# An edge-attention layer with expert networks: one gather table, expert chunks dealt over the rounds, bias added in PSUM

## What was changed

- One table of 24 values a node (values, source score, destination score) serves both gathers; the destination's upper bound is computed again in each round from the gathered score, so a gathered destination row has 24 values and not 8. The second table write goes.
- Chunk 0 and half of chunk 1 run ahead of the rounds; the other half of chunk 1 in round 0; chunks 2 and 3 in round 1; half a chunk in each round of the next four pairs. Two exponentials for the own and the last node's weight move behind the first round's exponential. The floor on the number of rounds stays as it was.
- The expert products no longer have a bias matmul, and the bias is not split into three bf16 parts. In the closing block TensorE puts x into the banks (with an identity) and adds combine weights times a block-diagonal of bias rows, which ScalarE builds; VectorE starts its last sums from the banks.
- The bias (32 transfers) and the norm's constants are loaded at the layer's start. In the closing block the scale by 1/deviation and beta's sum act on the head sums, not on the full width.

```diff
-EDGE_TOP, EDGE_MIX = 8, 4
+EDGE_TOP, EDGE_MIX = 8, 5
...
-                    p.did(dve.tensor_scalar(pairs_f[:, 0:1], most[:, 0:1], 7.0, 2.0 * EDGE_TOP * (EDGE_MIX + 1), ALU.add,
+                    p.did(dve.tensor_scalar(pairs_f[:, 0:1], most[:, 0:1], 7.0, 2.0 * EDGE_TOP * EDGE_MIX, ALU.add,
...
-            sp.dma_start(B2, b2.rearrange("e d -> (e d)").unsqueeze(0).to_broadcast([PARTS, E * D])
-                         ).then_inc(w_in, 16)
             sp.dma_start(keys[:], keys_dram).then_inc(keys_in, 16)
+            for t in range(T):
+                sp.dma_start(B2[E * t:E * (t + 1), :], b2).then_inc(norm_in, 16)
+            for i, a in enumerate((b_gat, gamma, beta)):
+                sp.dma_start(norm[:, i, :], a.unsqueeze(0).to_broadcast([P, HE])).then_inc(norm_in, 16)
...
+        def experts_on_pe(pe, q, experts=range(E)):
+            def project(e):
+                pe.wait_ge(activated, U * q + (e + 1) * HV)
+                wait_past(pe, y_moved, E * q + e - 1)
+                for i in range(CT):
+                    at = kit.bank[2 + e % 2][:, i * P:(i + 1) * P]
+                    for v in range(HV):
+                        last = pe.matmul(at, hs[:, (e * HV + v) % HS, i * P:(i + 1) * P], W2[:, e * HV + v, :],
+                                         start=(v == 0), stop=(v == HV - 1))
+                last.then_inc(projected, 1)
+            for n in range(HV * experts[0], HV * (experts[-1] + 1)):
+                wait_past(pe, activated, U * q + n - len(hidden_bank) + 1)
+                e, v = n // HV, n % HV
+                pe.matmul(hidden_bank[n % 4][:], W1[:, e, v * P:(v + 1) * P], xnT[:, bass.ds(CT * q, CT), :],
+                          start=True, stop=True).then_inc(hidden, 1)
+                if e > experts[0] and n % HV == HV - 1:
+                    project(e - 1)
+            project(experts[-1])
...
-                sp.dma_start(src_table.rearrange("(p t) c -> p t c", p=P), rows[:]).then_inc(table_out, 16)
-                sp.wait_ge(steps, S_DSTROW)
-                sp.dma_start(dst_table.rearrange("(p t) c -> p t c", p=P), dstrow[:]).then_inc(table_out, 16)
-                sp.wait_ge(table_out, 32)
-                sp.dma_start(lastrow[:], src_table[N - 1:N, :].to_broadcast([P, CAT])).then_inc(last_in, 16)
+                sp.dma_start(table.rearrange("(p t) c -> p t c", p=P), rows[:]).then_inc(table_out, 16)
+                sp.wait_ge(table_out, 16)
+                sp.dma_start(lastrow[:], table[N - 1:N, :].to_broadcast([P, CAT])).then_inc(last_in, 16)
...
-                pe.wait_ge(w_in, 64)
-                pe.wait_ge(b2_steps, B2_SPLIT)
+                pe.wait_ge(w_in, 48)
+                pe.wait_ge(consts_made, CONSTS)
...
-                            last = pe.matmul(at, ones[:], B2_part[:, e * D:(e + 1) * D], start=False, stop=True)
...
-                experts_chunk(0)
-                with pe.Fori(1, EARLY) as q:
-                    experts_chunk(q)
+                experts_on_pe(pe, 0)
+                experts_on_pe(pe, 1, halves[0])
                 pairs = read_pairs(pe)
                 def pair(k, mixed):
                     for par in par_:
                         if isinstance(k, int) and par == 0:
-                            experts_chunk(EARLY)
-                        if mixed:
-                            experts_chunk(EARLY + 1 + k, halves[par])
+                            experts_on_pe(pe, 1, halves[1])
+                        elif isinstance(k, int):
+                            experts_on_pe(pe, 2)
+                            experts_on_pe(pe, 3)
+                        elif mixed:
+                            experts_on_pe(pe, k + 3, halves[par])
...
-                        act.wait_ge(scored, 3 * (2 * k + par) + 3)
-                        act.activation(wt[:], e2[:], ACT.Exp).then_inc(weighed, 1)
+                        act.wait_ge(scored, 4 * (2 * k + par) + 4)
+                        act.activation(wt[:], below[:], ACT.Exp).then_inc(weighed, 1)
                         if isinstance(k, int) and par == 0:
-                            experts_chunk(EARLY)
-                        if mixed:
-                            experts_chunk(EARLY + 1 + k, halves[par])
+                            for w, ready in ((w_own, S_OWN), (w_last, S_LAST)):
+                                act.wait_ge(steps, ready)
+                                act.activation(w[:], w[:], ACT.Exp).then_inc(act_done, 1)
+                        if isinstance(k, int) and par == 0:
+                            experts_on_act(act, 1, halves[1])
+                        elif isinstance(k, int):
+                            experts_on_act(act, 2)
+                            experts_on_act(act, 3)
+                        elif mixed:
+                            experts_on_act(act, k + 3, halves[par])
...
-                            for out, table, index in ((from_src, src_table, src_i), (from_dst, dst_table, dst_i)):
+                            for out, index in ((from_src, src_i), (from_dst, dst_i)):
...
-                pool.wait_ge(table_out, 32)
+                pool.wait_ge(table_out, 16)
...
-                split = Steps(dve, b2_steps)
-                split.did(dve.memset(ones[:], 1.0))
-                split.did(dve.memset(zero[:], 0.0))
...
+                dve.memset(zero[:], 0.0).then_inc(consts_made, 1)
...
-                s.did(dve.tensor_copy(dstrow[:, :, 0:H], a_dst))
-                assert s.count == S_DSTROW
...
-                    dve.tensor_tensor(e1[:], fs[:, :, HE:SRC], fd[:, :, 0:H], ALU.add).then_inc(scored, 1)
-                    dve.wait_ge(scored, 3 * r + 1)
+                    dve.tensor_tensor(e1[:, :, 0, :], fs[:, :, HE:SRC], fd[:, :, SRC:CAT], ALU.add).then_inc(scored, 1)
+                    dve.tensor_tensor(e1[:, :, 1, :], fd[:, :, SRC:CAT], aall[:].unsqueeze(1).to_broadcast([P, TOP, H]),
+                                      ALU.add).then_inc(scored, 1)
+                    dve.wait_ge(scored, 4 * r + 2)
                     dve.scalar_tensor_tensor(out=e2[:], in0=e1[:], scalar=SLOPE, in1=e1[:], op0=ALU.mult,
                                              op1=ALU.max).then_inc(scored, 1)
-                    dve.wait_ge(scored, 3 * r + 2)
-                    dve.tensor_tensor(e2[:], e2[:], fd[:, :, H:DST], ALU.subtract).then_inc(scored, 1)
+                    dve.wait_ge(scored, 4 * r + 3)
+                    dve.tensor_tensor(below[:], e2[:, :, 0, :], e2[:, :, 1, :], ALU.subtract).then_inc(scored, 1)
...
+            @block.tensor
+            def _(pe):
+                def put_x(b):
+                    pe.matmul(base_bank[b][:], kit.ident[:], kit.x[:, BT * b:BT * (b + 1), :], start=True, stop=False,
+                              skip_group_check=True).then_inc(x_in_bank, 1)
+                for b in range(BLOCKS - 2):
+                    put_x(b)
+                pe.wait_ge(s_steps, S_ACC)
+                put_x(BLOCKS - 2)
+                pe.wait_ge(s_steps, S_COMB)
+                pe.transpose(base_bank[BLOCKS - 1][:, 0:P], comb.rearrange("p t e -> p (t e)"), kit.ident[:]
+                             ).then_inc(comb_turned, 1)
+                pe.wait_ge(combT_moved, 1)
+                for b in range(BLOCKS):
+                    if b == BLOCKS - 1:
+                        put_x(b)
+                    pe.wait_ge(bias_rows, BT * (b + 1))
+                    pe.wait_ge(x_in_bank, b + 1)
+                    pe.matmul(base_bank[b][:], combT, bias_of[:, BT * b:BT * (b + 1), :], start=False, stop=True,
+                              skip_group_check=True).then_inc(based, 1)
...
+                act.wait_ge(comb_turned, 1)
+                act.copy(combT, base_bank[BLOCKS - 1][:, 0:P]).then_inc(combT_moved, 1)
+                bias_rows_of(range(BIAS_PARTS[1], BIAS_PARTS[2]))
...
-                dve.wait_ge(s_act, 1)
+                step(dve.tensor_tensor(centred, centred, per_node(1), ALU.mult))
+                step(dve.tensor_reduce(score_h, centred.rearrange("p t (h e) -> p t e h", h=H), AX.X, ALU.add))
+                dve.wait_ge(s_act, 2)
                 step(dve.reciprocal(rstd[:], sd[:]))
-                step(dve.tensor_tensor(centred, centred, wide(rstd[:]), ALU.mult))
-                step(dve.tensor_tensor(centred, centred, per_node(1), ALU.mult))
-                step(dve.tensor_tensor(centred, centred, per_node(2), ALU.add))
-                step(dve.memset(score, -3e38))
-                step(dve.tensor_reduce(score[:, :, 0:EX], centred.rearrange("p t (h e) -> p t e h", h=H), AX.X,
-                                       ALU.add))
+                step(dve.tensor_tensor(score_h, score_h, rstd[:].unsqueeze(2).to_broadcast([P, T, EX]), ALU.mult))
+                step(dve.tensor_tensor(score[:, :, 0:EX], score_h, beta_sum.unsqueeze(1).to_broadcast([P, T, EX]), ALU.add))
...
-                                             in1=xt, op0=ALU.mult, op1=ALU.add).then_inc(added, 1)
```

(142 more changed lines are left out.)

1 line of the change is left out of this document (removed).

## What the kernel has to compute

```python
x = x + _L0_gnn_ref(_layernorm(x, axis=-1), adj, ...)
x = x + _L0_ffn_ref(_layernorm(x, axis=-1)[None], ...)[0]
x = x + _L1_gnn_ref(_layernorm(x, axis=-1), ..., adj)
x = x + _L1_ffn_ref(_layernorm(x, axis=-1)[None], ..., edge_index)[0]
# _L1_ffn_ref, with x its normalised input:
h = (x_flat @ W_gat).reshape(M, HEADS, NUM_EXPERTS)          # 4 heads, 4 experts
a_src = (h * att_src).sum(-1)
a_dst = (h * att_dst).sum(-1)
e = leaky_relu(a_src[src] + a_dst[dst], negative_slope=0.2)
e_max = segment_max(e, dst)
ee = exp(e - e_max[dst])
denom = segment_sum(ee, dst)
alpha = ee / (denom[dst] + 1e-16)
agg = segment_sum(h[src] * alpha[:, :, None], dst) + b_gat
scores = _layernorm(agg, ln_gamma, ln_beta).reshape(M, HEADS, NUM_EXPERTS).mean(1)
topk_s, topk_i = top_k(scores, TOP_K)                         # TOP_K = 2
w = softmax(topk_s, axis=-1)
for ei in range(NUM_EXPERTS):
    g = where(topk_i == ei, w, 0.0).sum(-1)
    hh = gelu(x @ W1[ei] + b1[ei], approximate=False)
    out = out + g[..., None] * (hh @ W2[ei] + b2[ei])
```

## The kernel as it stood

| what | value |
|---|---|
| median of three runs | 2108.91 us |
| the profiled execution | 2100.9 us, its span 2099.1 us |
| PE busy | 1775.0 us (85%) |
| DVE busy | 1701.5 us (81%) |
| ACT busy | 1069.6 us (51%) |
| POOL busy | 218.9 us (10%) |
| granted TensorE clock, mean | 0.917 |

### One profiled run, no edit

The page is one execution under the profiler, slowest core; times in us unless marked ns, Lnnn a source line. Parts: engine busy times, 40 slices in busy tenths (PEclk is TensorE's granted clock), DMA queues, the critical chain, the costliest instruction groups (busy, mean ns, idle before and its releaser), DMA issues. The chain is left out here.

```text
span 2099.1 us, 42551 instructions
## 1 busy us (share of the span) xinstructions
PE 1775.0 (85%) x17707; PEld 1303.7 (62%) x17707; DVE 1701.5 (81%) x4148; ACT 1069.6 (51%) x1163; POOL 218.9 (10%) x235
## 2 busy tenths in 40 slices
PE   2699999995899974399989998999899759999750
PEld 2466666665688864277767776777677546666430
DVE  6888889985999958788998999888989860676658
ACT  5433334323211115688878887888788434432100
POOL 0000000000000000000000000000000014377750
PEclk8799999995899997699999999999999959999875
DMA  4666667721000000500030003000000020000111
GB/s 85 150 147 146 159 150 167 170 79 41 11 22 22 12 7 3 180 32 22 22 101 22 22 22 101 22 32 22 21 22 22 1 73 5 4 7 6 7 4 41
DMA packets 63054, 114.54 MB, mean 55 GB/s; under 512 B 16459, under 2 KB 41107, under 8 KB 56598
## 3 DMA queue, kind: packets, MB, share of 16 engines
q0 software_dynamic: 10752, 35.14, 10.5%
q1 hardware_dynamic: 49814, 60.00, 8.9%
q10 hardware_dynamic: 2304, 16.78, 1.9%
HBM read 119.59 MB, written 25.85 MB: 69 GB/s over the span
## 5 line engine op out<-in xcount | busy, mean ns | idle before, releaser
L1198 ACT ACTIVATE ha_pos_act<-ha_p,t_steep_c 128x1024 fp8e4<-128x1024 f32 x608 | 670.9, 1143 | 119.0 <-PE bank L1328 115.9
L1328 PEld LDWEIGHTS bank<-t_VH,ha_pos_act 128*128 128x128 fp8e4 x4864 | 282.7, 98 | 167.0 <-DVE ha_pos_act L1221 69.5
L1328 PE MATMUL bank<-t_VH,ha_pos_act 128*128 128x102 bf16 x4864 | 322.1, 209 | 63.4 <-DVE ha_pos_act L1221 63.4
L1314 PE MATMUL bank<-t_VH,ha_adjT 128*128 128x408 bf16 x1024 | 363.1, 355 | 0.0
L1314 PE MATMUL bank<-t_VX,ha_adjT 128*128 128x408 bf16 x1024 | 344.9, 337 | 0.0
L667 PE MATMUL bank<-t_V,da_pos 128*128 128x387 bf16 x1024 | 336.7, 329 | 5.0 <-DVE da_neg L495 5.0
L667 PE MATMUL bank<-t_V,da_neg 128*128 128x387 bf16 x1024 | 337.9, 330 | 0.0
L1210 DVE TENSOR_SCALAR ha_pos_dve<-ha_p,t_neg_c 128x1024 fp8e4<-128x1024 f32 x416 | 311.5, 749 | 4.8 <-DMA ha_p<-p_rows 4.8
L1221 DVE TENSOR_TENSOR ha_pos_act<-ha_pos_act,ha_adjT 128x256 int32<-128x256 int32 x608 | 253.4, 421 | 2.4 <-DMA ha_adjT<-adjT_dram 2.4
L1328 PEld LDWEIGHTS bank<-t_VH,ha_pos_dve 128*128 128x128 fp8e4 x3328 | 189.8, 97 | 86.6 <-DVE ha_pos_dve L1221 27.5
L1328 PE MATMUL bank<-t_VH,ha_pos_dve 128*128 128x102 bf16 x3328 | 219.6, 209 | 19.7 <-DVE ha_pos_dve L1221 19.7
(11 more groups left out here) (300 smaller groups left out, 2400.1 us busy)
## 6 DMA issues: line engine op xcount, KB each, us to landing
t_rows<-in_adj POOLq DMA_DIRECT2D x32, 1024.0 KB, 10.9
adjT_dram<-da_adjT ACTq DMA_DIRECT2D x16, 1024.0 KB, 11.4
ha_p<-p_rows SPq DMA_DIRECT2D x32, 512.0 KB, 3.6
ha_adjT<-adjT_dram SPq DMA_DIRECT2D x64, 256.0 KB, 6.5
digits_dram<-da_digits SPq DMA_DIRECT2D x8, 512.0 KB, 4.1
ffn_digits<-digits_dram SPq DMA_DIRECT2D x8, 512.0 KB, 4.3
x_tiles<-in_x SPq DMA_DIRECT2D x4, 512.0 KB, 6.3
da_srow<-s_row SPq DMA_DIRECT2D x16, 128.0 KB, 9.7
```

The source lines that it names most:

```text
L1198: act.activation(slot[:].rearrange("p a b -> p (a b)"), prow[h % 2][:], ACT.Sigmoid, bias=tab["steep_c"][:, j, h:h + 1], scale=STEEP, satu ...
L1314: last = pe.matmul(kit.bank[4 + k][:, 0:PARTS * H * G1], adjT[q % 2][:, i // 2, j, (i % 2) * P:(i % 2 + 1) * P], cols, start=(j == 0), sto ...
L1328: last = pe.matmul(kit.bank[2 * (h % 2) + i // JT][:, i % JT * HCOLS:(i % JT + 1) * HCOLS], slot[:, i // 2, (i % 2) * P:(i % 2 + 1) * P], ...
```

## On the chip

Change in run time: -2.4%.

The changed kernel takes 2058.49 us, the median of four runs (2054.15 to 2061.85), against 2109.6 us before (now four runs): ratio 0.9759, 95% interval 0.9736 to 0.9782. Its profiled execution has a span of 2057.8 us, 41.3 us less than that of before.

A forecast was written before the change was run, and what follows sets the result against it. The prediction took GpSimd's gathers to pace the edge layer, with idle waits for indices ahead of them. Gains of 5 + 33 + 0.5, about 39 us off 2108.9, gave 2070 us, range 2055 to 2086.

The forecast's parts named there:

- gathers set the pace, and the wait ahead of them is what can be won: Edge layer: GpSimd's 16 gathers take about 21.5 us a round; of 48.9 us idle waiting for indices, 33 us is gained.
- one table lets the first gather start about 5 us earlier: Start of the edge layer: the first gather waits for one table instead of two, saving about 5 of 6.7 us.
- a new GpSimd wait of about 16 us remains: Edge layer rounds: two whole chunks in the second round hold up the third exponential, leaving GpSimd about 16 us of waiting.
- the bias matmuls as overlapped work behind GpSimd: TensorE in the edge layer: removing 128 matmuls, 29.1 us busy, only ensures half a chunk and a scatter fit in 21.5 us.
- the wider destination rows cost nothing: Edge layer gathers: wider destination rows should add no time, since source and destination gathers already last the same.
- the closing block comes out about even, 0.5 us shorter: Closing block: 1.0 us wait and about 1.5 us of VectorE passes go, some 2 us return; net -0.5 us.
- a lower granted clock could turn it slower: Edge layer: clock falls from 0.76 to about 0.6, TensorE needs 30 us a round, total about 2140 us; slower 0.03.
- the sum of 39 us: Whole kernel: first gather 5, GpSimd's index waits 33 and closing block 0.5 give about 39 us off 2108.9.

## Looking back

### Why the prediction was right, and which term it had mis-sized

**Main cause.** GpSimd's gathers (it fetches table rows for VectorE's edge indices) set the pace of the edge layer, and before the change GpSimd lost 48.9 us of it in two waits for indices; after it, 4.0 us. The indices were late because VectorE waited for exponentials that stood behind expert chunks (four node tiles through all four expert networks) in ScalarE's queue. Two parts of the change shorten that queue, about equally. With only the order of the chunks put back to the old one the kernel took 2073.15 us (GpSimd waits 23.4 us), so the new order is worth some 18 us of the 51; with only 128 bias matmuls put back it took 2079.48 us (27.1 us), so their removal is worth some 24; with both put back, 2099.97 us (49.3 us) against 2105.54 us for the kernel before in the same comparison. The two parts together are worth 45 us, the rest of the change about 6 (3.8 to 8.4), for which the traces show no full account: in them that last kernel's edge layer is only 1.1 us shorter than before.

**That gathers set the pace, and the wait ahead of them is what can be won:** right. After the change the 192 gathers with their issue fill 260.9 of the 264.9 us from the first gather's start to the last one's end. A round was put at 21.5 us; its own terms, 16 x (1.02 + 0.3), give 21.1, and the rounds took 21.3 us on average before (255.1 / 12) and 21.7 after.

**That one table lets the first gather start about 5 us earlier:** right, 6.6 us counted from the layer's first transfer. The kernel that keeps this, the score chain and the new closing block, but has the old order and the bias matmuls, saves 6.1 us. The earlier start does not explain that by itself: in that kernel's trace the first gather starts 6.8 us earlier, but the gathers take 5.1 us longer.

**That a new GpSimd wait of about 16 us remains, because two whole chunks in the second round hold up the third exponential:** the mechanism was right, and this is the term that was mis-sized. The waits are 4.0 us, nearly all of them where the third exponential is held up, ahead of the fifth round's gathers. The error lies in the chunk's length without bias. The prediction took the bias matmuls as overlapped work behind GpSimd that only had to fit, put half a chunk without them at 9.5 us, and priced half a chunk with a scatter (a round's rows added into the two PSUM banks) at some 18.5 us. Measured, they made up 5.7 us of a chunk: 19.7 us became 14.0, and half a chunk with a scatter takes 15.6 us, as TensorE's order of time in the changed kernel shows:

```profile
1803.85 3.60 PE L1481 MATMUL bank<-xnT,ea_W 128*128 x8
1807.29 3.73 PE L1473 MATMUL bank<-ea_W,ea_hs 128*128 128x128 f32 x32
1810.86 8.78 PE L1556 MATMUL bank<-ea_spread,ea_hot_lo 128*128 128x320 f32 x32
1819.47 3.60 PE L1481 MATMUL bank<-xnT,ea_W 128*128 x8
```

The row of the bias matmuls before shows 0.227 us each, and from a bias matmul's start to the next product's only 0.15 us pass; taking one out gave 0.35, since the float32 products around it also became faster, from 0.65 us a group to 0.45. 128 x 0.35 is 45 us of TensorE time, half again the 29.1 us busy in the row, and it did not lie behind GpSimd: chunks 0 to 3 stand ahead of exponentials that GpSimd's next indices wait for. There is luck in how near the 16 us came: no working was given for it, and with only the bias matmuls put back, where a chunk takes 19.7 us, close to the 19 that the prediction reckoned with, the waits were 27.1 us, 23.3 of them at that place. So the prediction took the chunks too long and the wait that such chunks cause too short, and the two errors partly cancelled.

**That the wider destination rows cost nothing:** so it is for a gather with no wide VectorE operation beside it, and open for the rest. Such destination gathers take 0.947 us on average before and 0.944 after. The gathers as a whole did become 5.8 us longer with their issue, and so they did in the four kernels that undo or replace parts of the change but keep its single table and score chain: 259.2 to 260.5 us against 255.1 before, by one profiled execution of each. So the price comes with something these kernels share, and not with the order of the chunks or the bias matmuls. It lies in the gathers of more than 1.1 us: 47 of them took 58.5 us before, 57 take 74.0 after. All but one before and two after run beside VectorE's one-hot or the product that spreads the weighted rows over it, wide operations with two inputs from SBUF; beside them most gathers take 1.16 to 1.95 us, clear of them 0.94 to 0.95. This is how one such place looks in the changed kernel, first GpSimd, then VectorE in order of time:

```profile
1824.73 0.95 POOL L1616 DMA_INDIRECT ea_fs<-edge_table,ea_src  x1 [0.30 <-issue]
1825.98 1.94 POOL L1616 DMA_INDIRECT ea_fd<-edge_table,ea_dst  x1 [0.30 <-issue]
1828.23 0.94 POOL L1616 DMA_INDIRECT ea_fs<-edge_table,ea_src  x1 [0.30 <-issue]
```

```profile
1825.88 1.23 DVE L1697 TENSOR_TENSOR ea_hot_lo<-ea_iota,ea_lo 128x1024 f32<-128x1024 f32 x1 [0.21 <-DVE ea_lo L1673]
1827.03 0.42 DVE L1699 TENSOR_TENSOR ea_hot_hi<-ea_iota,ea_hi 128x256 f32<-128x256 f32 x1
```

The Trainium skill, SBUF — State Buffer, section "Who interferes with whom", says that a VectorE instruction with two SBUF inputs contends with a GpSimd instruction that reads SBUF. The trace agrees, if the gather counts as one that reads SBUF, where its index list lies: 1.94 us beside the one-hot, 0.94 us just after it. Beside nothing but short two-input operations, of some 0.2 us each, a gather takes 0.94 to 0.99 us. Whether the wider rows, or the score chain's extra operation, make more gathers fall beside the wide operations was not tried by itself.

**That the closing block comes out about even, 0.5 us shorter:** it is 1.1 us longer, 55.3 against 54.2. The constants' wait and two passes went, but turning the weights and adding them into the banks holds the last sums up by 3.6 us, where some 2 were reckoned.

**That a lower granted clock could turn it slower:** it did not. In the stretches where chunks and scatters alternate the clock is 1.00 (its 2.4 GHz level throughout) and 0.89 on average; 0.76 comes only after the chunks are done, when TensorE idles between scatters, as before the change.

Together: the sum of 39 us became 51 by the medians. In the traces the edge layer became 45.5 us shorter: the new wait, at 4.0 us and not 16, adds 12 to the sum, the first gather 1.6 and the way from the last gather to the closing block 1.0; the longer gathers take off 5.8 and the closing block 1.6. The remaining 5 us lie in no term of the sum, and their cause stays open. The time lies inside the range given, near its lower end.

### What to carry to other kernels

Where one engine sets the pace of a loop, look for its first idle times and follow them back through the in-order queues: here 60 us of waits for an exponential of 0.23 us came from what was written ahead of it. What a small matmul costs is not its own row: read the spacing of the group with and without it, since the neighbours may slow down too. A part that runs mostly beside the pace-setter can still set the start of the loop; price it in the stretch where it stands ahead of a wait.

### What was not expected of the hardware

- A bf16 matmul of 3 x 128 by 128 columns between float32 products of 128 columns cost 0.35 us (3.19 to 1.79 us for an expert's four), with 0.227 us in its own row; one of 512 columns ahead of 16 float32 records cost 0.5 us (2.30 us), with 0.39 in its row.
- The same kind of gather took 0.94 us clear of VectorE's wide operations and up to 1.95 us beside its one-hot.
